# Order of TensorE's list, rank counts and weight loads in a transformer block with routed experts

## The diff under test

TensorE's list: the matmuls of queries and keys stand behind the weighted values and not ahead of them. The rank counts of four tiles and the running fill of the experts are computed in one region of five parts: one matmul spreads the fill over all five, one adds the counts within each tile, and four add each tile to all later parts; VectorE then copies the new fill, and does not add to it. The loads of the first two experts' weights are issued on ScalarE's queue, where those of experts 2 and 3 stood already, ahead of them. GpSimd's own code is the same as before.

```diff
--- before.py
+++ after.py
@@ -467,12 +467,6 @@
                 sp.dma_start(results[bass.ds(n * K * G, K * G), :].rearrange("(p r) c -> p r c", p=P),
                              zeros[:].unsqueeze(1).to_broadcast([P, K * J, C])).then_inc(s_results_zeroed, 16)
 
-            def load_raw(e):
-                slot = e % 4
-                sp.dma_start(raws[slot][:, 0:HF], W1[e]).then_inc(raw_in[slot], 16)
-                sp.dma_start(raws[slot][:, HF:2 * HF].rearrange("p (k c) -> p k c", c=C),
-                             W2[e].rearrange("(k p) c -> p k c", p=P)).then_inc(raw_in[slot], 16)
-
             load_first(0, s_x_early[0])
             sp.dma_start(norm1[:, 0:1], ln1_w.unsqueeze(1)).then_inc(s_qkv_in, 16)
             sp.dma_start(norm1[:, 1:2], ln1_b.unsqueeze(1)).then_inc(s_qkv_in, 16)
@@ -480,8 +474,6 @@
             sp.dma_start(wk[:], Wk.rearrange("h c s -> c h s")).then_inc(s_qkv_in, 16)
             sp.dma_start(wv[:], Wv.rearrange("h c s -> c h s")).then_inc(s_qkv_in, 16)
             load_first(1, s_x_early[1])
-            load_raw(0)
-            load_raw(1)
             load_first(2, s_x_early[2])
             sp.dma_start(h32[:].rearrange("n a g -> n (a g)"), noise_rows).then_inc(s_noise_in, 16)
             sp.dma_start(wo[:], Wo).then_inc(s_consts_in, 16)
@@ -594,15 +586,6 @@
                                                  k_bd[:, :, at], start=False, stop=(j == J - 1),
                                                  tile_position=(0, b * T))
                     m.then_inc(s_s_made, 1)
-                n = t + 1
-                if live(n):
-                    pe.wait_ge(s_hT_made, n + 1)
-                    if isinstance(n, int) and n == 0:
-                        pe.wait_ge(s_qkv_in, QKV)
-                    nc.tensor.matmul(ps[:, 4, :], wq[:].rearrange("c h s -> c (h s)"), hT[:],
-                                     start=True, stop=True).then_inc(s_q_made, 1)
-                    nc.tensor.matmul(ps[:, 6, :], wk[:].rearrange("c h s -> c (h s)"), hT[:],
-                                     start=True, stop=True).then_inc(s_k_made, 1)
                 n = t - 1
                 if live(n):
                     apart(pe, (s_p_bd, n * BD + BD),
@@ -616,6 +599,15 @@
                     m.then_inc(s_o_made, 1)
                 n = t + 1
                 if live(n):
+                    pe.wait_ge(s_hT_made, n + 1)
+                    if isinstance(n, int) and n == 0:
+                        pe.wait_ge(s_qkv_in, QKV)
+                    nc.tensor.matmul(ps[:, 4, :], wq[:].rearrange("c h s -> c (h s)"), hT[:],
+                                     start=True, stop=True).then_inc(s_q_made, 1)
+                    nc.tensor.matmul(ps[:, 6, :], wk[:].rearrange("c h s -> c (h s)"), hT[:],
+                                     start=True, stop=True).then_inc(s_k_made, 1)
+                n = t + 1
+                if live(n):
                     wait(pe, s_v_copied, n)
                     for j in range(J):
                         m = nc.tensor.matmul(ps[:, 5, j * P:(j + 1) * P], hT[:, j * P:(j + 1) * P],
@@ -625,17 +617,14 @@
                 if live(n):
                     pe.wait_ge(s_route, n * ROUTE + 8)
                     wait(pe, s_route, n * ROUTE)
-                    nc.tensor.matmul(ps[:, 7, 384:384 + J * E1].rearrange("p (j e) -> p j e", e=E1), ones_row[:],
-                                     fill[0:1].unsqueeze(1).to_broadcast([1, J, E1]), start=True, stop=False)
-                    for j in range(J):
-                        rank = ps[:, 7, 384 + j * E1:384 + (j + 1) * E1]
-                        nc.tensor.matmul(rank, before[:], hot_any[:, j, :], start=False, stop=False)
-                        for i in range(j):
-                            nc.tensor.matmul(rank, ones[:], hot_any[:, i, :], start=False,
-                                             stop=(i == j - 1 and j == J - 1))
-                    for j in range(J):
-                        m = nc.tensor.matmul(ps[:, 7, 384 + J * E1:384 + (J + 1) * E1], ones[:], hot_any[:, j, :],
-                                             start=(j == 0), stop=(j == J - 1))
+                    counts = ps[:, 7, 384:384 + (J + 1) * E1].rearrange("p (j e) -> p j e", e=E1)
+                    nc.tensor.matmul(counts, ones_row[:], fill[0:1].unsqueeze(1).to_broadcast([1, J + 1, E1]),
+                                     start=True, stop=False)
+                    nc.tensor.matmul(counts[:, 0:J], before[:], hot_any[:], start=False, stop=False)
+                    for i in range(J):
+                        m = nc.tensor.matmul(counts[:, i + 1:J + 1], ones[:],
+                                             hot_any[:, i].unsqueeze(1).to_broadcast([P, J - i, E1]),
+                                             start=False, stop=(i == J - 1))
                     m.then_inc(s_rank_made, 1)
                 n = t - 2
                 if live(n):
@@ -859,8 +848,8 @@
                     act.dma_start(split[e * P:(e + 1) * P, 0:2 * HF], wcut[e % 4][:, w].bitcast(F32)
                                   ).then_inc(cut_out[e % 4], 16)
 
-            load_raw(2)
-            load_raw(3)
+            for e in range(4):
+                load_raw(e)
             nc.scalar.preload_act_table_set("natural_log_exp_and_others")
             act.wait_ge(s_pool_consts, 1)
             pipeline(nc.scalar, step)
@@ -1032,8 +1021,7 @@
                 n = t - 3
                 if live(n):
                     dve.wait_ge(s_rank_made, n + 1)
-                    ev.tensor_tensor(fill[:], fill[:], ps[:, 7, 384 + J * E1:384 + (J + 1) * E1],
-                                     ALU.add).then_inc(s_route, 1)
+                    ev.tensor_copy(fill[:], ps[:, 7, 384 + J * E1:384 + (J + 1) * E1]).then_inc(s_route, 1)
                     ev.tensor_tensor(rowhot[:], hot[:], ps[:, 7, 384:384 + J * E1].rearrange(
                         "p (j e) -> p j e", e=E1).unsqueeze(1).to_broadcast([P, K, J, E1]),
                                      ALU.mult).then_inc(s_route, 1)
```

## The program it belongs to

```python
h = _layer_norm(x, ln1_w, ln1_b)
q, k, v = h @ Wq, h @ Wk, h @ Wv                  # 4 heads of 32 channels
wei = softmax(where(causal, q @ k^T * C**-0.5, NEG_INF))
x = x + (wei @ v) @ Wo + bo
nx = _layer_norm(x, ln2_w, ln2_b)
noisy = nx @ Wr + br + noise * softplus(nx @ Wn + bn)
_, idx = jax.lax.top_k(noisy, 2)                  # 2 of 8 experts for each token
router_out = softmax(where(topmask, noisy, NEG_INF))
non_skip = sigmoid(nx @ Wsk + bsk) <= 0.5
for e in range(8):
    fe = relu(nx @ W1[e] + b1[e]) @ W2[e] + b2[e]
    expert_out = expert_out + router_out[..., e:e + 1] * fe
final = where(non_skip, x + expert_out, x)
```

## Where the time went without the edit

| What | Value |
|---|---|
| Time, median of 3 runs (lowest to highest) | 989.27 us (986.13 to 994.07) |
| The profiled execution: its own time, its span | 985.56 us, 982.9 us |
| TensorE's mean granted clock in it | 0.783 |
| PE busy, records of matmuls | 651.6 us (66%), 4844 |
| VectorE, ScalarE, GpSimd busy | 559.7, 506.1, 430.6 us |
| Chain that ended last: PE, issue, VectorE | 36%, 13%, 6% |
| GpSimd's scatters of rows (256): busy, idle before them | 252.6 us, 317.0 us |
| DMA moved | 143.85 MB, mean 146 GB/s |

### Profiler output for the unedited kernel

How to read it: one execution, slowest core, us unless ns; L and a number is a source line. 1 busy time by engine, 2 the same in 40 slices (tenths; PEclk the granted TensorE clock), 3 DMA queues, 4 the chain that set the end, 5 groups by cost and what they waited for, 6 DMA issues and landing times.

```text
span 982.9 us, 19253 instructions
## 1 busy us (share of the span) xinstructions
PE 651.6 (66%) x4844; PEld 474.8 (48%) x4844; DVE 559.7 (57%) x2095; ACT 506.1 (51%) x1081; POOL 430.6 (44%) x490
## 2 busy tenths in 40 slices
PE   2377776776776676776676776309999999982000
PEld 1244553553564453564464554307777777761000
DVE  3364554554454464554455454336777877772998
ACT  4465554555455465555455453308887888870000
POOL 5323345344345445345445444642655666563000
PEclk9688677678678688678678786558999999996555
DMA  7844233233233233233233224557677676733998
GB/s 225 239 147 132 73 87 98 70 84 99 66 83 103 67 89 101 66 85 102 66 79 108 57 73 113 124 175 255 225 234 224 237 238 219 244 128 103 320 332 286
DMA packets 143293, 143.85 MB, mean 146 GB/s; under 512 B 25251, under 2 KB 113412, under 8 KB 143265
## 3 DMA queue, kind: packets, MB, share of 16 engines
q1 hardware_dynamic: 107744, 107.84, 37.0%
q10 hardware_dynamic: 23232, 19.93, 6.4%
q0 software_dynamic: 12288, 15.77, 5.1%
HBM read 73.86 MB, written 62.78 MB: 139 GB/s over the span
## 4 chain that ended last, share of the span: by engine, by line
PE 36%; issue 13%; DVE 6%; another core or an unknown queue 2%; POOL 2%; DVEq 2%; DMA 2%; ACT 1%; POOLq 0%; SPq 0%; ACTq 0%
PE ps L573 5%; PE ps L700 3%; PE ps L612 3%; PE ps L702 3%; PE ps L701 3%; PE ps L712 3%; PE ps L713 3%; PE ps L714 3%; DVE z L1160 2%; PE ps L621 2%; PE ps L655 2%; DVE z L1165 2%; PE ps L602 2%; POOL expert_rows L1238 2%
## 5 line engine op out<-in xcount | busy, mean ns | idle before, releaser
L1238 POOL DMA_INDIRECT expert_rows<-pay,rows_of x256 | 252.6, 987 | 317.0 <-DVE rows_of L1050 244.4
L1255 POOL DMA_INDIRECT expert_results<-z,words x128 | 135.7, 1060 | 109.8 <-DVE z L1127 78.0
L612 PE MATMUL ps<-hlo,v_sb 128*32 128x128 f32 x1024 | 82.4, 383 | 77.5 <-issue 73.5
L743 ACT ACTIVATE z<-xres,shift,rstd 128x128 f32 (+1 forms) x256 | 105.0, 481 | 39.3 <-DVE shift L989 28.3
L995 DVE TENSOR_REDUCE smax<-ps 128x16 f32<-128x512 f32 x32 | 22.1, 690 | 181.0 <-remote 181.0
L1141 DVE TENSOR_TENSOR hlo<-h,hhi 128x512 fp32r<-128x512 f32 x128 | 89.4, 698 | 50.9 <-ACT hhi L887 42.9
L612 PEld LDWEIGHTS ps<-hlo,v_sb 128*32 128x32 f32 x1024 | 50.4, 151 | 129.2 <-issue 119.9
L885 ACT ACTIVATE h<-ps,w1x 128x512 f32<-128x512 f32 x128 | 88.4, 691 | 39.3 <-PE ps L702 31.3
L887 ACT ACTIVATE hhi<-ps,w1x 128x512 fp32r<-128x512 f32 x128 | 87.7, 685 | 0.0
L787 ACT ACTIVATE qT<-ps 128x512 f32<-128x512 f32 x32 | 19.0, 593 | 128.2 <-remote 101.2
L602 PE MATMUL ps<-hT,wq 128*128 128x512 f32 x64 | 46.0, 772 | 38.0 <-issue 31.6
(11 more groups left out here) (156 smaller groups left out, 1415.3 us busy)
## 6 DMA issues: line engine op xcount, KB each, us to landing
w1x<-split_weights SPq DMA_DIRECT2D x33, 514.0 KB
w2x<-split_weights SPq DMA_DIRECT2D x33, 512.5 KB
expert_results<-zeros SPq DMA_DIRECT2D x32, 512.0 KB
pay<-expert_rows SPq DMA_DIRECT2D x33, 264.0 KB
xres<-in_r_x SPq DMA_DIRECT2D x32, 256.0 KB, 6.0
hhi<-kT SPq DMA_DIRECT2D x128, 64.0 KB
hlo<-pT SPq DMA_DIRECT2D x128, 64.0 KB
hhi<-expert_results SPq DMA_DIRECT2D x16, 512.0 KB, 5.8
```

Source lines behind the costliest of these rows:

```text
L612: m = nc.tensor.matmul(ps[h * HS:(h + 1) * HS, O_BANK, j * P:(j + 1) * P], v_sb[:, odd, j, h * HS:(h + 1) * HS], p_bd[:, :, (j * H + h) * ...
L743: m = nc.scalar.activation(z[:, j:j + 1], tile(xres, n, j), ACT.Identity, bias=shift[:, which, j:j + 1], scale=rstd[:, which, j:j + 1])
L1238: g.indirect_dma_start(rows, bass.IndirectOffsetOnAxis(ap=rows_of[:, odd, k * J + j:k * J + j + 1], axis=0), pay[:, odd, k, j, :], None, b ...
L1255: g.indirect_dma_start(results, bass.IndirectOffsetOnAxis(ap=words[:, slot, j:j + 1], axis=0), yrow[slot][:, j, :], None, bounds_check=K * ...
```

## Forecast, written ahead of the run

The prediction took a ring of ranks, rows and GpSimd's scatters, with TensorE crawling meanwhile, to bound the loop. Queries and keys at +68 us, ranks at -7 us and a start moving either way gave about +60 us: 1050 us, range 980 to 1085.

## On the chip

Change in run time: +5.5%.

The kernel became slower: 1042.8 us (median of 10 runs, 1039.97 to 1047.15) against 988.4 us (median of 10), a ratio of 1.0548 with a 95% interval of 1.0518 to 1.0577.

The account below looks back on a forecast made before the run.

Parts of the forecast that it names:

- a ring: Loop, about 90 to 565 us: ranks, rows_of, eight GpSimd scatters while TensorE crawls, then TensorE runs on; some 26 times.
- that term: Loop, TensorE: queries and keys run after the crawl, ahead of the ranks; +2.6 us a step over 26 steps, +68 us.
- A detail of the step: TensorE during the scatters: the 32 short weighted values stand in the crawl, 0.3 to 1.5 us of them moving into it.
- The ranks: TensorE's ranks in each step: nine records fewer, saving 0.2 to 0.3 us a step, -7 us.
- The start: Start-up: the weight rows move it by a few microseconds either way.
- the sum: Whole kernel: the loop's +68 us, the ranks' -7 us and the start's few microseconds either way, about +60 us.
- The other side: Loop: weighted values fill TensorE's wait, queries and keys cost nothing after, shorter ranks count; about 980 us; over 1% faster 0.17.

## Afterwards

### Why the prediction held

The forecast was 1050 us with a range of 980 to 1085; 1042.8 us was measured, and slower by over 1% had been given 0.71.

*What bounds the loop.* It was argued that a step is a ring: ranks, row numbers, eight scatters on GpSimd during which TensorE crawls (it starts single records, mostly 0.7, 1.4 or 2.1 us apart and not every 0.7 us as the prediction read it), resumption, ranks. This held. With the scatters left out TensorE's waits for "issue" ahead of scores and weighted values vanished, and a step fell from 18.61 to 11.19 us.

*What makes the change slower.* It was argued that the queries and keys, which had run before or in the crawl, would run after it, ahead of the ranks. That is the main cause of the measured outcome: with the order alone changed the kernel took 1041.84 us against 987.61, as much as the whole change, and with the order put back the rest took 984.21 us. In the trace the stage from TensorE's resumption to the end of the ranks grew from 5.23 to 6.72 us in the mean of 23 rings, the stage of the scatters and the crawl from 11.58 to 11.86 us, and the ring by 1.77 us; in the rings read record by record TensorE never idles between its resumption and the end of the ranks. The crawl is a condition: without scatters the same order costs 0.03 us a step. Moving the keys alone cost 32.7 us, with VectorE waiting longer for the ranks (32.8 us against 17.0 in the same 300 us).

One rival is left. In the full change VectorE's wait for the ranks shrinks to 3.2 us (8.7 us with the order alone), because ahead of it in VectorE's list stands a wait for ScalarE's exponentials, of 14.0 us (28.0 us) where the kernel before shows none. ScalarE copies the queries, now made later, ahead of those exponentials. So two chains end nearly together in the changed ring, and TensorE's ranks are the last by some 0.25 us. A run with TensorE's new order and the copy of the queries put behind the exponentials, which would tell the two apart, was not made.

*The size of that term was too large.* Predicted was +2.6 us a step, from four long records of queries and keys at about 4 us in all, less some weighted values that were to move the other way; measured +1.77 us a ring. The sum of the stage tells why. In the changed ring from 301.86 us the queries and keys take 2.87 us (315.92 to 318.79), not 4, since two of their four records already ran at the higher pace (2.07 us for the first two, 1.16 for the others). In every second ring before, some of them had run behind the crawl already, and were no new cost: one record of the keys (1.12 us) in the ring from 329.94 us, both (1.86 us at 376.00) in most of the others. The prediction had put all four in the crawl or ahead of it. And the values behind them took 1.0 us in place of 2.0 and 1.4 us. The granted clock is the row for it: 0.50 and 0.66 over the stage in two rings before, 0.67 after, a mixture of TensorE's 1.2 and 2.4 GHz levels. In the changed ring it was 0.50 from the resumption to 317.79 and 0.95 from there to the end of the ranks, with TensorE busy throughout; the second half of the longer stretch gives part of its cost back.

*A detail of the step was wrong.* The weighted values were to stand in the crawl and move 0.3 to 1.5 us of their work there. In most rings of the changed kernel none do: in the one from 301.86 us the crawl begins seven scores before the scores' end and all 32 weighted values follow it. With the order alone changed, four did stand in the crawl in nearly every second ring, and this was worth little: 20.40 us for such a ring (from 297.89 us) against 20.52 us for the next, where one did. When the scatters start, TensorE is still in the output projection, with the router's to come, where before it stood there only in every second ring. In the changed kernel the queries' copy is late on ScalarE, and with it the second norm and TensorE's transposes (0.91 us of waiting ahead of them in one ring). That this chain moves the crawl's start is read from the traces, not tested by a run. With the queries alone moved the kernel took 1066.6 us, longer than with both, and the crawl fell on the scores there too; but VectorE's wait for the exponentials, 28.7 us in 300 us, was as long with the order alone (28.0 us), and why the one costs more than the other stays open.

*The ranks.* Seven records for sixteen were to save 0.2 to 0.3 us a step, 7 us in all. They saved nothing in the ring: 18.61 us with them and without them in the old order, 20.38 and 20.35 us in the new. In a changed ring the ranks end at 320.40, but VectorE's reciprocal of the probabilities' sum, ahead in its list, ends at 320.15: even free ranks would gain at most 0.25 us there. In the old order the median without one outlying execution fell by 5.0 us (982.57 against 987.61; 0.5%, interval 0.2 to 0.8%), which the profiled rings don't show; where it lies is open.

*The start.* "A few microseconds either way" was too little: the first scatters came 9.4 us later. With the order alone they came 6.3 us later, and the traces show TensorE with nothing to do there but wait up to 6.85 us for the spread probabilities. The other 3 us go to the weight loads on ScalarE's queue by elimination only (ranks and loads together, without the order, came 2.1 us later).

*Luck in the number.* The loop was put at +61 us (68 less 7 for the ranks) and gave +49.5 us between the two profiled executions; the start gave 9.4 us and what lies behind the 29th group 5.7 us, for which the sum had a few microseconds or nothing. These errors partly cancel, so that the sum came nearer than its terms.

*The other side.* The strongest way to a faster kernel was that the moved records fill a wait and cost nothing after it, 980 us. What was moved came after the wait, not into it.

### What to carry to other kernels

If an engine is slowed or stopped for a stretch of every step, ask of each piece of its list whether it runs before, in or after that stretch; only what runs after it, up to the event that starts the next stretch, is on the ring. Independent matmuls with many columns belong ahead of the stretch, and a later result moves every in-order list that has its consumer ahead of something urgent (here the copy of the queries ahead of the exponentials). A cut on such a list pays only up to the next chain that ends beside it: nine records fewer in the ranks were worth nothing.

### What the runs showed of the hardware

While GpSimd issues a group of indirect DMAs (1.27 us from one to the next, about 10.6 us with the two small operations behind them), TensorE starts some more records at full pace (counted from the first scatter's start, 43 in the changed kernel's ring from 301.86 us, 46 and 50 in the rings of the kernel before from 311.47 and 329.94 us) and then mostly one every 0.7, 1.4 or 2.1 us, whether the record is a score or a 512-column product, and resumes in most rings about 1.0 to 1.4 us after GpSimd's last operation. ScalarE and VectorE are kept waiting for TensorE's results too: the copy into `hT`, whose transposes the trace ends at 304.00, started at 313.66, within 0.02 us of TensorE's resumption, and in the kernel before VectorE's reading of scores that the trace ends at 313.85 started at 323.31, 0.20 us after it. As the ends of matmuls in a trace are modelled, it stays open whether those results were late or only the word of them. Without the scatters none of this is seen and the step is 40% shorter (11.19 us against 18.61).

One ring bears on it with the kernel as it was. In the kernel before, the second scatter of the group at 348.75 us started 3.27 us after the first, in place of 1.38 us; TensorE got through its scores, queries, keys, weighted values and values at full pace before it slowed, and the ring took 15.65 us. What links the two engines no run here shows.

The Trainium skill (DMA: Bandwidth & Descriptors, SWDGE vs HWDGE vs iDMA) says that for DMAs issued from GpSimd a program there computes each descriptor and writes it into rings in SBUF; the traces agree so far as GpSimd is busy 987 ns in the mean for each scatter, but whether that writing is what holds TensorE was not tried.
